# Second layer: the feed-forward block's normalising, turning over and router logits moved into the attention's block

### Which function is being tuned?

```python
x = x + tanh(g_xattn[1]) * _L1_xattn_ref(_layernorm(x), ctx, ctx, mask, ...)
x = x + tanh(g_ffn[1]) * _L1_ffn_ref(_layernorm(x), router_w, w_gate, w_up, w_down, sh_gate, sh_up, sh_down, sh_gate_w)

def _layernorm(x, axis=-1, eps=1e-05):
    return (x - mean(x)) / sqrt(var(x) + eps)

def _L1_ffn_ref(x, ...):                        # x: 2048 tokens x 256
    probs = softmax(x @ router_w)               # 32 experts
    topk_w, topk_idx = top_k(probs, 4);  topk_w /= sum(topk_w)
    routed = sum over the 4 chosen experts of topk_w * expert(x)
    sh = (silu(x @ sh_gate) * (x @ sh_up)) @ sh_down
    sh = sh * sigmoid(x @ sh_gate_w)
    return routed + sh
```

### What was edited?

The separate `stats_phase` block becomes a block in which SP alone clears semaphores. Roots, normalising, turning over and logits are done at the end of the attention's block, with these differences:

- `rstd` is made in two parts: for batches 0 to 11 (`READY`) in turns 14 and 15, for batches 12 to 15 after the last `gather_stats`.
- `xn[0]` and `xn[1]` are made by ACT (as `rstd * x + shift`, with `shift = -mean * rstd` by DVE), `xn[2]` by POOL, `xn[3]` by DVE.
- `turn_over(0)` stands on PE in turn 16, ahead of the output product of turn 17; the other turns and all logits follow behind the last turn. The logits of `t` = 0 to 2 share bank 7, those of 3 go to bank 4.
- In `routing1_phase` PE begins with `up(0)` and DVE with the softmax. SP issues the two weight loads and then all four stores of `xn` with no wait between. DVE's wait for POOL's tables (`made`) stands later.
- The router weights `wr` are loaded in the attention's block; `yt`'s last buffer is an older one used again.

```diff
--- before.py
+++ after.py
-def stats_phase(nc, r, name, clear=None, measured=False):
...
-            nc.vector.tensor_scalar(r.var[:, :], r.mv[:, :, 1], EPS, None, ALU.add).then_inc(s_var, 1)
-            dve.wait_ge(s_std, 1)
-            ch.link(nc.vector.reciprocal(r.rstd[:, :], r.std[:, :]))
...
-            nc.scalar.activation(r.std[:, :], r.var[:, :], ACT.Sqrt).then_inc(s_std, 1)
...
+def clear_phase(nc, clear):
+
+    block = nc.Block(no_gpsimd_drain=True)
+    with block as block:
+
+        @block.sync
+        def _(sp):
+            for n, first in enumerate(clear):
+                if n == 0 or clear[n - 1] != first - 1:
+                    last = first
+                    while last + 1 in clear:
+                        last += 1
+                    sp.sem_clear(range(first, last + 1))
...
+        NB, NT = 4, B // 4
+        READY = (NT - 1) * NB
+        wr = sb("wr", [128, KD, E1 + 1])
+        shift = sb("shift", [128, 2 * NB])
+        xn = [r.V[:, t * NB:(t + 1) * NB, :] for t in range(NT)]
+        xT = r.kT[:, :, :, :].rearrange("p o b s -> p o (b s)")
+        XK = (r.banks[0:2], r.banks[2:4])
+        LOG = [r.banks[7][:, t * NB * (E1 + 1):(t + 1) * NB * (E1 + 1)] for t in range(NT - 1)] + [r.banks[4][:, 0:NB * (E1 + 1)]]
+        xn_sb = [sem(f"xn_sb{t}") for t in range(NT)]
...
+            sp.dma_start(wr[:, :, :], a["L1_router_and_gate_w"].rearrange("(k p) n -> p k n", p=128)).then_inc(wr_in, 16)
...
+            pool.wait_ge(rstd2_sb, 1)
+            for n in range(NB):
+                b = 2 * NB + n
+                last = nc.gpsimd.tensor_scalar(xn[2][:, n, :], r.X[:, b, :], r.mv[:, b, 0:1], r.rstd[:, b:b + 1],
+                                               ALU.subtract, ALU.mult)
+            last.then_inc(xn_sb[2], 1)
...
+            def turn_over(t):
+                pe.wait_ge(xn_sb[t], 1)
+                if t < 2:
+                    pe.wait_ge(p_sb, NJ * B)
+                else:
+                    pe.wait_ge(xk0_sb, t - 1)
+                    pe.wait_ge(xk1_sb, t - 1)
+                for k in range(KD):
+                    for n in range(NB):
+                        last = nc.tensor.transpose(XK[t % 2][k][:, n * S:(n + 1) * S], xn[t][:, n, k * 128:(k + 1) * 128],
+                                                   r.ident[:, :])
+                last.then_inc(xk_ps, 1)
+
+            def logits(t):
+                pe.wait_ge(xk0_sb, t + 1)
+                pe.wait_ge(xk1_sb, t + 1)
+                if t == 0:
+                    pe.wait_ge(wr_in, 16)
+                    pe.wait_ge(osT_sb, B)
+                if t == NT - 1:
+                    pe.wait_ge(pt_sb, 3 * B)
+                for n in range(NB):
+                    for k in range(KD):
+                        last = nc.tensor.matmul(LOG[t][:, n * (E1 + 1):(n + 1) * (E1 + 1)],
+                                                xT[:, k, (t * NB + n) * S:(t * NB + n + 1) * S],
+                                                wr[:, k, :], start=k == 0, stop=k == KD - 1)
+                last.then_inc(l_ps, 1)
...
+                if t == B:
+                    turn_over(0)
+            turn_over(1)
+            logits(0)
+            turn_over(2)
+            logits(1)
+            turn_over(3)
+            logits(2)
+            logits(3)
 
...
+            def root_again(n, part):
+                act.wait_ge(var2_sb, n + 1)
+                nc.scalar.activation(r.std[:, part], r.var[:, part], ACT.Sqrt).then_inc(std2_sb, 1)
+
+            def take_turned_rows(t):
+                act.wait_ge(xk_ps, t + 1)
+                nc.scalar.copy(xT[:, 1, t * NB * S:(t + 1) * NB * S], XK[t % 2][1][:, :]).then_inc(xk1_sb, 1)
+
+            root_again(0, slice(0, READY))
+            act.wait_ge(rstd2_sb, 1)
+            act.wait_ge(v_sb, B)
+            for t in range(2):
+                for n in range(NB):
+                    b = t * NB + n
+                    last = nc.scalar.activation(xn[t][:, n, :], r.X[:, b, :], ACT.Identity, bias=shift[:, b:b + 1],
+                                                scale=r.rstd[:, b:b + 1])
+                last.then_inc(xn_sb[t], 1)
+            take_turned_rows(0)
+            take_turned_rows(1)
+            root_again(1, slice(READY, B))
+            take_turned_rows(2)
+            take_turned_rows(3)
...
+                nc.vector.bn_aggr(r.mv[:, ORDER[b], :], r.stats[:, ORDER[b], :]).then_inc(mv_sb, 1)
+
+            def add_eps(count, part):
+                dve.wait_ge(mv_sb, count)
+                nc.vector.tensor_scalar(r.var[:, part], r.mv[:, part, 1], EPS, None, ALU.add).then_inc(var2_sb, 1)
+
+            def invert_again(n, part):
+                dve.wait_ge(std2_sb, n + 1)
+                dve.wait_ge(xb_sb, B)
+                ch.link(nc.vector.reciprocal(r.rstd[:, part], r.std[:, part]))
+
+            def take_turned_rows(t):
+                dve.wait_ge(xk_ps, t + 1)
+                dve.wait_ge(s_ps, NJ * B)
+                nc.vector.tensor_copy(xT[:, 0, t * NB * S:(t + 1) * NB * S], XK[t % 2][0][:, :]).then_inc(xk0_sb, 1)
...
+                if t == B - 2:
+                    add_eps(READY, slice(0, READY))
                 if 0 <= t < B:
                     take_sums(t)
+                if t == B - 1:
+                    invert_again(0, slice(0, READY))
+                    nc.vector.scalar_tensor_tensor(out=shift[:, :], in0=r.mv[:, 0:2 * NB, 0], scalar=-1.0, in1=r.rstd[:, 0:2 * NB],
+                                                   op0=ALU.mult, op1=ALU.mult).then_inc(rstd2_sb, 1)
+                if t == B:
+                    take_turned_rows(0)
+            add_eps(B, slice(READY, B))
+            take_turned_rows(1)
+            invert_again(1, slice(READY, B))
+            for n in range(NB):
+                b = READY + n
+                last = nc.vector.tensor_scalar(xn[NT - 1][:, n, :], r.X[:, b, :], r.mv[:, b, 0:1], r.rstd[:, b:b + 1],
+                                               ALU.subtract, ALU.mult)
+            last.then_inc(xn_sb[NT - 1], 1)
+            take_turned_rows(2)
+            take_turned_rows(3)
+            dve.wait_ge(l_ps, NT - 1)
+            nc.vector.tensor_copy(LG[:, 0:READY, :], r.banks[7][:, 0:READY * (E1 + 1)].rearrange("p (b e) -> p b e", b=READY))
+            dve.wait_ge(l_ps, NT)
+            nc.vector.tensor_copy(LG[:, READY:, :], LOG[NT - 1].rearrange("p (b e) -> p b e", b=NB)).then_inc(lg_sb, 1)
+            dve.wait_ge(lg_sb, 1)
...
-            sp.dma_start(wr[:, :, :], a["L1_router_and_gate_w"].rearrange("(k p) n -> p k n", p=128)).then_inc(wr_in, 16)
             for n in range(WGU_SOON // WGU_STEP, E1 // WGU_STEP):
                 load_gate_up(sp, a, wgu, wgu_in, n)
             for t in range(NT):
-                sp.wait_ge(xb_sb, t + 1)
...
-                        pool.wait_ge(xt_ps, 2 * i + 2)
...
-            turn_over(0)
-            pe.wait_ge(wr_in, 16)
-            for t in range(NT):
-                if t + 1 < NT:
...
             pe.wait_ge(shared_in, 16 * 3)
             up(0)
...
-            for t in range(NT):
-                act.wait_ge(xt_ps, t + 1)
-                nc.scalar.copy(xT[:, 1, t * NB * S:(t + 1) * NB * S], XK[t % 2][1][:, :]).then_inc(xt1_sb, 1)
...
-            for t in range(NT):
-                for n in range(NB):
-                    b = t * NB + n
-                    last = nc.vector.tensor_scalar(xn[t][:, n, :], r.X[:, b, :], r.mv[:, b, 0:1], r.rstd[:, b:b + 1],
-                                                   ALU.subtract, ALU.mult)
-                last.then_inc(xb_sb, 1)
-                if t > 0:
-                    dve.wait_ge(xt_ps, t)
-                    nc.vector.tensor_copy(xT[:, 0, (t - 1) * NB * S:t * NB * S], XK[(t - 1) % 2][0][:, :]).then_inc(xt0_sb, 1)
...
-            dve.wait_ge(made, 10)
...
+            dve.wait_ge(made, 10)
...
-        attention1_phase(nc, r, a, early, w_raw, shared_in, x_dram, wgu, wgu_in)
-        stats_phase(nc, r, "ln_ffn1", clear=sorted(nc.released_uncleared_semaphores), measured=True)
+        LG = ctx.enter_context(nc.sbuf_tensor("LG", [128, B, E1 + 1], F32))
+        attention1_phase(nc, r, a, early, w_raw, shared_in, x_dram, wgu, wgu_in, LG)
+        clear_phase(nc, sorted(nc.released_uncleared_semaphores))
```

More of the change, by code:

```diff
@@ L56, in __init__ @@
         self.banks = [ctx.enter_context(nc.psum_tensor(f"bank{i}", [128, 512], F32)) for i in range(8)]
-def stats_phase(nc, r, name, clear=None, measured=False):
[L61 to L75, removed]
-            nc.vector.tensor_scalar(r.var[:, :], r.mv[:, :, 1], EPS, None, ALU.add).then_inc(s_var, 1)
-            dve.wait_ge(s_std, 1)
-            ch.link(nc.vector.reciprocal(r.rstd[:, :], r.std[:, :]))
-        @block.scalar
-        def _(act):
-            act.wait_ge(s_var, 1)
-            nc.scalar.activation(r.std[:, :], r.var[:, :], ACT.Sqrt).then_inc(s_std, 1)
[L85 to L93, removed]
+def clear_phase(nc, clear):
[9 more added lines that the diff above has]
```

(44 more changed lines are left out.)

6 lines of the change are left out of this document (1 added, 5 removed).

### Where does the old version spend its time?

One profiled execution on the slowest core, in us unless ns is written; L12 is line 12 of the kernel. 1 busy time (PEld: TensorE's weight loads), 2 busy tenths in 40 slices (PEclk: granted clock), 3 DMA queues, 4 the chain that ended last, 5 costly groups with the idle time before them and its releaser, 6 DMA issues. The chain is left out here.

```text
span 1305.6 us, 26094 instructions
## 1 busy us (share of the span) xinstructions
PE 1233.9 (95%) x9183; PEld 936.2 (72%) x9184; DVE 759.3 (58%) x1547; ACT 666.9 (51%) x1511; POOL 689.5 (53%) x686
## 2 busy tenths in 40 slices
PE   4999897999999999999999998999799989999986
PEld 3677656888888888888888885677565655555545
DVE  6787675444445454444444426777659646566654
ACT  2877854554555455455455436766332135555543
POOL 5565305566655655566666444333016737777750
PEclk9999998999999999999999998999879999999998
DMA  7334343444444444455544539100220058888868
GB/s 258 53 60 63 58 146 112 99 105 106 108 106 103 91 88 99 111 112 112 112 109 107 127 65 332 59 8 2 71 92 1 13 154 242 245 247 247 236 173 322
DMA packets 139031, 161.72 MB, mean 124 GB/s; under 512 B 79141, under 2 KB 104363, under 8 KB 137648
## 3 DMA queue, kind: packets, MB, share of 16 engines
q1 hardware_dynamic: 104656, 106.23, 27.3%
q0 software_dynamic: 32256, 52.46, 19.7%
q10 hardware_dynamic: 2016, 1.71, 0.4%
HBM read 122.60 MB, written 39.85 MB: 124 GB/s over the span
## 5 line engine op out<-in xcount | busy, mean ns | idle before, releaser
L1402 POOL DMA_INDIRECT x_dram<-e_y,rows x128 | 217.4, 1699 | 191.0 <-ACT e_y L1511 165.7
L1546 DVE TENSOR_TENSOR e_hid<-e_sg,bank 128x512 f32<-128x512 f32 x128 | 88.1, 688 | 129.0 <-PE bank L1437 95.4
L1498 ACT CAST e_hidden_hi<-e_hid 128x512 fp32r<-128x512 f32 x128 | 79.5, 621 | 162.0 <-DVE e_hid L1546 162.0
L1437 PE MATMUL bank<-e_xg_hi,e_w_hi 128*128 128x512 f32 x512 | 159.0, 392 | 2.0 <-issue 2.0
L1340 POOL DMA_INDIRECT spare<-xn_dram,rows x128 | 125.0, 976 | 66.2 <-issue 38.4
L1437 PE MATMUL bank<-e_xg_hi,e_w_lo 128*128 128x512 f32 x512 | 158.6, 391 | 0.0
L1437 PE MATMUL bank<-e_xg_lo,e_w_hi 128*128 128x512 f32 x512 | 158.4, 391 | 0.0
L1549 DVE TENSOR_TENSOR e_hidden_lo<-e_hid,e_hidden_hi 128x512 fp32r<-128x512 f32 x128 | 88.6, 692 | 88.0 <-ACT e_hidden_hi L1498 88.0
L2102 PE MATMUL bank<-w,e_xT 128*64 128x384 f32 x320 | 112.5, 495 | 6.2 <-issue 3.2
L1511 ACT ACTIVATE e_y<-bank,shares 128x256 f32<-128x256 f32 x128 | 60.8, 475 | 105.3 <-PE bank L1450 105.0
L2102 PE MATMUL bank<-e_wt,e_xT 128*64 128x384 f32 x320 | 113.6, 499 | 0.0
(11 more groups left out here) (330 smaller groups left out, 2631.7 us busy)
## 6 DMA issues: line engine op xcount, KB each, us to landing
w<-in_L_ffn_w SPq DMA_DIRECT2D x48, 512.0 KB
kT<-in_L_down SPq DMA_DIRECT2D x108, 192.0 KB
wgu<-in_L_gate_up SPq DMA_DIRECT2D x8, 1536.0 KB, 9.5
V<-in_L_down SPq DMA_DIRECT2D x52, 192.0 KB
kT<-ys_dram SPq DMA_DIRECT2D x4, 1024.0 KB, 7.9
xn_dram<-V SPq DMA_DIRECT2D x5, 512.0 KB, 11.0
X<-in_x SPq DMA_DIRECT2D x4, 512.0 KB, 10.0
b_cT<-in_ctx_p SPq DMA_DIRECT2D x4, 512.0 KB, 13.0
```

Source lines behind the costliest of these rows:

```text
L1402: nc.gpsimd.indirect_dma_start(out=x_dram[:, :], out_offset=bass.IndirectOffsetOnAxis(ap=rows[:, e, q:q + 1], axis=0), in_=y[q][:, :], in_ ...
L1437: last = nc.tensor.matmul(bank[f % 2][:, :], w[:, k * F0 + f * 128:k * F0 + (f + 1) * 128], x[:, k, h * SLOTS:(h + 1) * SLOTS], start=(w, ...
L1498: nc.scalar.copy(hidden[0][:, f, :], hid[f % 2][:, :]).then_inc(hi_sb, 1)
L1546: nc.vector.tensor_tensor(hid[f % 2][:, :], sg[f % 2][:, :], U_BANK[f % 2][:, :], ALU.mult).then_inc(hid_sb, 1)
```

### How fast was the old version?

| | us |
|---|---|
| median of 3 runs | 1305.9 (1297.75 to 1308.65) |
| the profiled execution, its own time | 1307.36 |
| its span | 1305.6 |
| mean granted clock of TensorE | 0.975 of 2.4 GHz |

### What did the forecast say?

PE was taken as the bound: block start 947.9 plus 17.2 us, set by the store, puts up(1) at 965.1 instead of 975.70; 1305.9 less 10.6 gives 1295.3 us, range 1290 to 1303.

### Faster or slower?

Faster: a run takes 0.66% less time than it did.

| | median us | runs | lowest to highest |
|---|---|---|---|
| before | 1305.7 | 20 | 1296.78 to 1309.23 |
| changed | 1294.61 | 20 | 1291.36 to 1296.59 |

The medians are 11.1 us apart, and the changed median is 0.7 us from the forecast of 1295.3. The ratio over all undisturbed runs is 0.9934 (95% interval 0.9915 to 0.9953), less of a gain than the medians show. The profiled execution of the change took 1294.78 us (span 1293.1), that of before 1307.36 (1305.6).

The account below looks back on a forecast made before the run.

Parts of the forecast that it names:

- The block between: Between attention and routing: two barriers stay with SP's clears between them, 1.3 us (bounds 0.94 and 2.7) instead of 2.7.
- The drain: End of the attention: PE is the bound from 933.05 on, no wait for xn[0], 11.4 us of work at full clock.
- The clock: Turning over and logits: the clock falls only in logits 2 and 3, costing 1.7 us; block starts at 947.9.
- Rival A: Full clock throughout the drain; block starts at 946.2, gain 12.3 us, time 1293.6; chance 0.25.
- The stores: Start of routing: POOL's first product waits for stores 0 and 1, 15.2 us behind the block's start (bounds 11 and 17.6).
- DVE's wait for the count: In the routing: was 1.56 us and was to grow; a shorter wait than before would show the prediction wrong.
- a sign of being wrong: At PE's first product of up(1): no wait there; the prediction expected about 2 us (2.1).
- Sum: First product of up(1) at 965.1 instead of 975.70, so 10.6 us come off the kernel's end.
- the mark: The first product of up(1) on PE, at 975.70 before, by which the prediction measures the gain.
- rival B: In the drain the clock falls where it did or sooner; block starts at 955.7, gain 2.8 us, 1303.1; chance 0.17.

Follow-up runs that it names:

- e10: The kernel before, unchanged, one profiled execution; 1297.58 us, mean granted clock 0.983, in the lower of the two groups of times.
- e7: The changed kernel with all four groups of rows normalised by VectorE, none by ScalarE and GpSimd; median 1297.93 us (12 runs, 1293.38 to 1302.92).
- e3: The changed kernel, no edit, run beside the kernel with useless products on one chip; median 1292.8 us (8 runs).
- e4: The changed kernel with useless products on PE behind the last logits (3) and beside the clearing of semaphores (4); median 1293.54 us (8 runs).
- e8: The changed kernel with the first turning over behind the last output product; median 1294.77 us (7 runs).
- e11: The changed kernel, no edit, run beside e12; median 1295.56 us (11 runs).
- e1: The kernel before, unchanged, run to see its scatter; 3 of 12 executions in the lower group of times, 9 in the upper.
- e9: The kernel before, unchanged, one profiled execution; 1308.0 us, clock 0.974, in the upper group of times.
- e2: The kernel before with useless products on PE between the attention and turning over; median 1295.64 us (11 runs), ratio to before 0.994.
- e6: The changed kernel with stores ahead of the weight loads and e4's useless products; median 1290.86 us (6 runs).
- e12: The same kernel as e6, run again beside the changed kernel; median 1293.22 us (9 runs).

### Why was the prediction right?

The number was right, and the mechanism was: PE is the bound from the attention's end on, and what brings `up(0)` forward comes off the end. By its own steps:

- **The block between, 1.3 us.** From DVE's last copy (944.35) to its first operation in the routing it is 1.30, and none of its operations lies between the two barriers. Right; but 1.3 was a choice within 0.94 to 2.7, and that it fits to a tenth is luck.
- **The drain, PE the bound.** Right: PE is busy 9.99 of 10 us, and no wait for `xn[0]`. `turn_over(0)` starts 2.44 us behind the last turning back, 932.89 in the ruler of before; 933.1 within 0.3 was forecast. 11.4 us for PE at full clock were forecast from the end of its turning; it was 932.23 to 944.02, 11.8, with one unforeseen wait of 0.4 for ACT's `xn[1]`. ACT's eight operations took 4.04, one each 0.49 us (0.586 long, overlapped), and not at most 0.475: the row of an operation out of a bank was no bound for one out of SBUF with a scale and a bias.
- **The clock.** Wrong in size: it did not fall in logits 2 and 3 (1.7 us counted), only in the gap behind them. Rival A had this right, with its start at 946.2; in the ruler of before the start came at 930.45 + 15.86 = 946.3. e10 shows why the inference from the earlier trace rows failed. The row shows an execution in which the clock, once lost, did not come back in turning over and logits; it does not show that they lose it. That this drain kept the clock is no rule either: in e7 it was lost at the first logits. The Trainium skill ("TensorE: Matmul & The Clock Gate", "What's actually happening") says that activity releases the throttle. This drain (1.00) and e10 agree with that, the 20 busy us of before at 0.50 do not.
- **The stores, 15.2 us.** Too long by 1.5: POOL's first product stood at 13.46 to 13.94 in the six profiles with the stores behind the loads (changed, e3, e4, e7, e8, e11). In the changed kernel's profile the second store was issued 2.3 us behind the block's start, where it had been 3.1, and landed 11.2 us later, where it had taken 12.5. With 15.8 in place of 17.2 to `up(1)`, PE's wait was 0.4 and not 2.1. In e11 there was none, which the prediction names as a sign of being wrong: the store sets `up(1)` only where the slow start of `up(0)` is not the longer of the two. DVE's wait for the count grew from 1.56 to 3.59 us, as forecast.
- **Sum.** 10.6 us forecast, 13.6 up to the mark: 1.6 from the start of the block, 1.4 from the store. The span shows 12.5, since the experts took 1.7 more (and the first part 0.7 less), and the medians 11.1, since before's median holds executions of both groups. The two terms were off by 3.0 us in the same direction; that the time still came within 0.7 us is luck, made by the longer experts and by before's median.
- **What the argument lacked.** It read one execution of before as the kernel. Rows of that execution are those of 52 in 78; in the other 26 the same change brings 4.2 us up to the mark (e10; 3.1 against e11's profile), and about 3 in time (1297.5 to 1294.3). The range of the three runs shown before, 1297.75 to 1308.65, held that already, and no step asked why. So the median of before, from which the forecast is reckoned, is itself one that depends on how many executions fall in each group.
- **Slips in the working, none of which moves the forecast.** From 936.23 to 938.02 it is 1.8 us, not 2.1. From 935.8 on only two turnings over are left, not 2.7: 17.4 us at half clock against 8.6, and rival B's block would start at 955.0. 259 GB/s at a share of 0.66 is 0.39 MB per us, not 0.42. And rival B's own time, 1303.1, lies just outside the range that is said to take in most of it.

Not settled: what makes the clock come back in one execution and not in the next, at the same work (e1, e9 against e10), and what keeps it in the changed kernel but not in every run of e7.

### What carries over to other kernels?

When a stretch runs at the lower clock, ask where it was lost, not what runs there: here a drain with 3.5 busy of 5.7 us and then a pause cost 9 us in the turning over and logits that followed. Work moved into such a drain paid twice against the 52 executions of 78 that had lost the clock, and useless products there paid almost as well (e2). And where a few runs of a kernel spread as those of before do (1297.75 to 1308.65 in three), look for two groups, with the mean clock of each run beside its time, before costing an edit from one profile.

### What did the runs show of the hardware?

- The turning over and the logits (33-column products behind a weight load each) ran at 1.00 for the 9 to 11 us that they lasted in the changed kernel, e2 and, from the first logits on, e10, and at 0.50 for 20 us in before, e1 and e9. In e7 the clock was 1.00 when the second turning over began and fell to 0.50 about 2.3 us later, at the first logits, with PE busy all the while. So the kind of work alone did not tell the clock. The same instructions took 10.9 us in e2 and 20.2 in before.
- GpSimd's four subtract-and-multiply operations on 128x256 took 4.85 us beside a busy VectorE, 1.21 each, against 1.23 in the earlier trace rows; VectorE's own in that time kept their lengths (0.26, 0.42 and 0.48 us for L1258, L1261 and L1269 and their like).
- Seven useless 512-column products of 0.2 us across two barriers cost 0.9 us of start (e6, e12) at full clock and 1.7 (e4) where the clock fell among them.
